# A new order of stages on all five engines of an eight-core graph and slice-mixing kernel

## What was changed

Each engine's list is put in another order, in both halves. The multiset of stages on each engine is the same, and no instruction, wait or buffer is altered.

```diff
--- before.py
+++ after.py
@@ -84,19 +84,20 @@
 
 
 FIRST_ORDER = {
-    "tensor": """Hot-12 Hot-1 Hot-1 K1 A3 A4 Hot-7 A6 A7 A8 Hot-5 Warm-0 P0-0 Warm-1 Warm-2 A14 A15 Hot-2 H-0 A3' H-1 Y-0 H-2 A4'
-        A6' Y-1 A18 A7' A8' A19 H-3 Y-2 H-4 Y-3 H-5 A14' Y-4 A15' H-6 Y-5 H-7 Y-6 H-8 Y-7 H-0' Y-8 A18' H-1' A19' Y-0'
-        H-2' Y-1' C3 H-3' C4 H-4' Y-2' H-5' Y-3' C6 Y-4' C8 H-6' Y-5' H-7' Y-6' H-8' C12 Y-7' Y-8'""",
-    "scalar": """K0 A3 E6 A6 A7 A10 A14 A15 P5-0 A16 H-0 H-1 A3' H-2 E6' A6' M0 P3-0 A18 A7' P6-0 P5-1 A10' H-3 H-4 P3-1 H-5 A14'
-        P2-0 A15' P4-0 A16' H-6 H-7 H-8 P6-1 H-0' A18' H-1' P5-2 H-2' M0' C3 H-3' H-4' C6 P3-2 C7 H-5' C8 H-6' P5-3 H-7'
-        H-8' C12 P6-2 P6-3""",
-    "gpsimd": """P1-0 P1-1 P1-2 P1-3 K0 A1 P0-0 P1-4 W-0 A12 A1' W-1 W-2 P1-5 W-3 P5-0 W-4 W-5 A12' P0-1 P6-0 W-6 W-7 W-8 P5-1 C1
-        C10 P6-1 P5-2 Z0 P5-3 P0-2 P4-0 P6-2 P6-3""",
-    "vector": """K0 A0 A1 A2 A4 K1 A5 A4' W-0 A7 A9 A11 B11 A12 A0' A13 W-1 W-2 A15 A16 A1' P1-0 A17 A2' P1-4 L-0 R-0 W-3 L-1 A5'
-        R-1 P1-1 W-4 L-2 A7' A9' M2 W-5 T-0 T-1 A11' P3-0 L-3 B11' A12' T-2 L-4 A13' W-6 W-7 T-3 L-5 C4 A16' A15' T-4
-        W-8 L-6 A17' T-5 L-7 T-6 R-0' L-8 R-1' T-7 L-0' T-8 C0 P1-2 L-1' M2' C1 T-0' C2 P1-3 L-2' L-3' P3-1 C5 P2-0 L-4'
-        T-1' T-2' C7 T-3' L-5' T-4' C9 C10 L-6' T-5' C11 L-7' T-6' L-8' C12 T-7' T-8'""",
-    "sync": """K0 W-0 K1 K2 W-1 K3 W-2 P5-0 P0-0 W-3 P6-0 P6-1 P5-1 W-4 P1-0 W-5 W-6 W-7 W-8 P5-2 P6-2 P5-3 P7-0 P1-1 P6-3""",
+    "tensor": """Hot-12 Hot-1 Hot-1 Hot-7 K1 A3 A4 A6 A7 A8 Hot-5 P0-0 Warm-0 Warm-1 A14 A15 Warm-2 Hot-2 H-0 A3' H-1 Y-0
+        H-2 A4' A6' Y-1 A18 A7' A8' A19 H-3 Y-2 H-4 Y-3 H-5 A14' Y-4 A15' H-6 Y-5 H-7 Y-6 H-8 Y-7 H-0' Y-8 A18'
+        H-1' Y-0' H-2' A19' Y-1' C3 H-3' C4 H-4' Y-2' Y-3' C6 H-5' Y-4' C8 H-6' Y-5' H-7' Y-6' H-8' C12 Y-7' Y-8'""",
+    "scalar": """K0 A3 E6 A6 A7 A10 P5-0 P3-0 A14 A15 P2-0 A16 H-0 H-1 A3' H-2 E6' A6' A18 M0 A7' P6-0 P5-1 A10' H-3 H-4
+        P3-1 H-5 A14' P4-0 A15' A16' H-6 H-7 H-8 P5-2 H-0' H-1' A18' M0' H-2' P6-1 P3-2 C3 H-3' H-4' C6 P6-2 C7
+        H-5' C8 H-6' H-7' H-8' P5-3 C12 P6-3""",
+    "gpsimd": """P1-0 P1-1 P1-2 P1-3 K0 A1 P0-0 P1-4 W-0 A12 A1' W-1 W-2 P1-5 P5-0 W-3 W-4 W-5 A12' P6-0 P0-1 W-6 W-7 W-8
+        P4-0 C1 P5-1 P6-1 P6-2 P5-2 C10 Z0 P0-2 P5-3 P6-3""",
+    "vector": """K0 A0 A1 A2 K1 A4 A5 A7 W-0 A9 P1-0 A11 B11 A12 W-1 P1-1 A13 P1-4 A4' A0' A15 A16 A1' A17 C4 W-2 A2' L-0
+        L-1 R-0 P1-2 P1-3 P3-0 A5' R-1 W-3 W-4 L-2 A7' A9' M2 T-0 T-1 A11' W-5 L-3 B11' A12' T-2 L-4 A13' T-3 W-6
+        L-5 A16' A15' W-7 W-8 T-4 A17' L-6 T-5 L-7 R-0' T-6 L-8 P3-1 R-1' T-7 L-0' T-8 C0 C1 L-1' C2 M2' T-0'
+        L-2' L-3' T-1' C5 L-4' T-2' T-3' C7 P2-0 L-5' T-4' C9 L-6' T-5' C10 L-7' C11 T-6' L-8' C12 T-7' T-8'""",
+    "sync": """K0 K1 K2 W-1 W-0 P5-0 K3 P0-0 P6-0 P6-1 P1-0 W-2 P5-1 W-4 W-3 W-5 W-7 W-6 P5-2 W-8 P7-0 P1-1 P5-3 P6-3
+        P6-2""",
 }
 
 POOL_BUILDS = 6
@@ -1011,20 +1012,27 @@
 
 
 LAST_ORDER = {
-    "tensor": """Fa-0 Keep-4 Fa-1 Keep-5 Fa-2 Keep-2 Fb-0 C3' Keep-2 C4' Fc-0 Fb-1 Fa-3 Keep-1 Ft-0 C6' Fc-1 Ft-1 C8' Keep-3 Fb-2 Keep-4 Ft-2 Keep-3 Fc-2 Fb-3 C12' Fc-3 Fa-0' DT Fa-1' X-0 Ft-3 Fa-2' Fb-0' X-1 Fb-1' X-2 Ft-0' Fc-0' X-3 X-4 Ft-1' Fa-3' DA Fb-2' Sm-0 Sx-0 Fc-1' Sx-1 Ft-2' Sm-1 Sx-2 Sx-3 Sm-2 Fb-3' Z-0 Ft-3' Fc-2' Z-1 Sa-0 Fc-3' Z-2 Sm-3 Sa-1 Sb-0 X-0' Z-3 Sb-1 Sc-0 Sa-2 DT' X-1' Sc-1 Sd-0 X-2' Se-0 Sb-2 X-3' Sa-3 Sc-2 X-4' Sd-1 DA' Sg-0 Sd-2 Se-1 Sx-0' Sm-0' Sb-3 Sx-1' Sx-2' Sa-0' Sm-1' Sc-3 Z-0' Sd-3 Se-2 Sg-1 Se-3 Sg-2 Sa-1' Sx-3' Sg-3 Sm-2' Sb-0' Z-1' Sa-2' Sb-1' Sc-0' Z-2' Sc-1' Sd-0' Sm-3' Sa-3' Sb-2' Se-0' Sd-1' Sg-0' Sc-2' Z-3' Sb-3' Se-1' Sd-2' Sc-3' Sg-1' Se-2' Sd-3' Sg-2' Se-3' Sg-3'""",
-    "scalar": """Fa-0 Fe-0 Fe-1 Fa-1 C3' Fa-2 Fc-0 Fe-2 C6' Fa-3 Ft-0 C7' Fe-3 Ft-1 Fc-1 C8' Ft-2 Fc-2 C12' Fc-3 Fa-0' Fe-0' DT
-        Fe-1' Fa-1' X-0 Ft-3 Xs-0 Fa-2' X-1 De X-2 Ft-0' Fe-2' Fc-0' Xs-1 Xs-2 X-3 X-4 Ft-1' Xs-3 DA Xs-4 Fa-3' Fe-3'
-        Sx-0 Sx-1 Ft-2' Sx-2 Sx-3 Fc-1' Ft-3' Fc-2' Z-0 Z-1 Fc-3' Z-2 X-0' Z-3 Sq-0 Sc-0 DT' Xs-0' Sc-1 Sq-1 X-1' Sd-0
-        X-2' Se-0 Xs-1' Sc-2 Xs-2' X-3' De' X-4' Sd-1 Xs-3' DA' Xs-4' Sq-2 Sx-0' Sx-1' Se-1 Sx-2' Sq-3 Sd-2 Sc-3 Sd-3
-        Se-2 Se-3 Z-0' Sx-3' Sq-0' Z-1' Sc-0' Sc-1' Sd-0' Z-2' Sq-1' Se-0' Sc-2' Sd-1' Z-3' Sq-2' Se-1' Sq-3' Sc-3'
-        Sd-2' Se-2' Sd-3' Se-3'""",
-    "gpsimd": """C1' Fe-0 Fe-1 Fe-2 Fe-3 C10' Fe-0' Fe-1' Pd-0 Fe-2' Fe-3' Sb-0 Pd-1 Sb-1 Pd-2 Pd-3 Sq-0 Sb-2 Sb-3 Sq-1 Sq-2 Sq-3
-        Sb-0' Pd-0' Pd-1' Pd-2' Sb-1' Pd-3' Sb-2' Sq-0' Sb-3' Sq-1' Sq-2' Sq-3'""",
-    "vector": """C0' C1' Fa-0 Wz-0 C2' C4' Fa-1 Fe-0 Wz-1 Fe-1 Fb-0 Fa-2 C5' Fc-0 Fb-1 Fa-3 C7' Fe-2 Fe-3 Fb-2 C9' Fc-1 C10' C11'
-        Fc-2 Fb-3 C12' Fc-3 Fa-0' DT Fa-1' D1 Fe-0' Fe-1' X-0 Fb-0' D2 Fb-1' X-1 Fa-2' X-2 Fe-2' Fc-0' D3 X-3 X-4 Fa-3'
-        Fb-2' Sm-0 Fe-3' Sm-1 Sm-2 Fc-1' Fb-3' Fc-2' Sa-0 Fc-3' Sm-3 Sa-1 Sy-0 Sy-1 X-0' DT' Sc-0 Sa-2 Sc-1 D1' X-1'
-        X-2' Sy-2 D2' Sc-2 X-3' D3' X-4' Sg-0 Sa-3 Sm-0' Sy-3 Sm-1' Sc-3 Sa-0' Sg-1 Sg-2 Sg-3 Sa-1' Sy-0' Sm-2' Sy-1'
-        Sc-0' Sa-2' Sc-1' Sm-3' Sa-3' Sy-2' Sg-0' Sc-2' Sy-3' Sc-3' Sg-1' Sg-2' Sg-3'""",
+    "tensor": """Keep-4 Fa-0 Fa-1 Keep-5 C3' Keep-2 Keep-2 Fb-0 Fa-2 C4' Keep-1 Fc-0 Fb-1 C6' Fa-3 Ft-0 Fc-1 Ft-1 C8' Fb-2
+        Fc-2 Ft-2 Keep-3 Keep-4 Fb-3 Keep-3 C12' Fc-3 Ft-3 Fa-0' DT Fa-1' X-0 X-1 Fa-2' Fb-0' X-2 Fb-1' Fc-0' X-3
+        Ft-0' X-4 Ft-1' Fa-3' DA Fb-2' Fc-1' Sm-0 Sx-0 Sx-1 Ft-2' Sx-2 Sm-1 Sx-3 Fb-3' Z-0 Fc-2' Ft-3' Z-1 Sm-2
+        Sa-0 Fc-3' Z-2 Sa-1 Sm-3 Sb-0 DT' Z-3 X-0' Sb-1 Sa-2 Sc-0 X-1' X-2' Sc-1 Sd-0 X-3' Se-0 Sa-3 Sb-2 Sd-1
+        Sc-2 X-4' DA' Sg-0 Sd-2 Sb-3 Se-1 Sm-0' Sx-0' Sx-1' Sc-3 Sa-0' Sg-1 Sd-3 Se-2 Sm-1' Sa-1' Se-3 Sm-2' Sg-2
+        Sx-2' Sx-3' Sg-3 Z-0' Sb-0' Z-1' Sb-1' Sa-2' Sc-0' Z-2' Sc-1' Sd-0' Sb-2' Se-0' Sm-3' Sa-3' Sg-0' Sc-2'
+        Z-3' Sd-1' Sb-3' Se-1' Sd-2' Sc-3' Sg-1' Se-2' Sd-3' Sg-2' Se-3' Sg-3'""",
+    "scalar": """Fa-0 Fe-0 Fe-1 C3' Fa-1 Fa-2 Fc-0 C6' C7' Fa-3 Fe-2 Ft-0 Fe-3 Fc-1 Ft-1 C8' Fc-2 Ft-2 C12' Fc-3 Fe-0'
+        Fa-0' DT Fa-1' Ft-3 X-0 Fe-1' X-1 Xs-0 Xs-1 Fa-2' X-2 Fe-2' X-3 De Ft-0' Fc-0' Xs-2 X-4 Ft-1' Fa-3' DA
+        Xs-3 Xs-4 Fe-3' Sx-0 Sx-1 Ft-2' Fc-1' Sx-2 Sx-3 Fc-2' Ft-3' Z-0 Fc-3' Z-1 Sq-0 Z-2 Z-3 X-0' DT' Sc-0 X-1'
+        Xs-0' Sq-1 X-2' Sc-1 Xs-1' Sd-0 Se-0 Xs-2' X-3' De' Sd-1 Sc-2 Xs-3' X-4' Sq-2 DA' Xs-4' Sd-2 Se-1 Sc-3
+        Sq-3 Sx-0' Sd-3 Se-2 Se-3 Sx-1' Sx-2' Sx-3' Z-0' Z-1' Sc-0' Sc-1' Sq-0' Sq-1' Sd-0' Se-0' Z-2' Z-3' Sq-2'
+        Sc-2' Sd-1' Sq-3' Se-1' Sc-3' Sd-2' Se-2' Sd-3' Se-3'""",
+    "gpsimd": """C1' Fe-0 Fe-1 Fe-2 Fe-3 C10' Fe-0' Fe-1' Fe-2' Sb-0 Fe-3' Pd-0 Pd-1 Sb-1 Pd-2 Sb-2 Pd-3 Sq-0 Sq-1 Pd-0'
+        Sb-3 Sq-2 Sq-3 Pd-1' Sb-0' Sb-1' Pd-2' Pd-3' Sq-0' Sb-2' Sq-1' Sq-2' Sb-3' Sq-3'""",
+    "vector": """C0' Wz-0 C1' Fa-0 C2' Fe-0 Fa-1 C4' Wz-1 Fe-1 Fb-0 Fa-2 C5' Fc-0 Fb-1 C7' Fa-3 Fe-2 Fc-1 Fe-3 Fb-2 C9'
+        C10' Fc-2 C11' Fb-3 C12' Fc-3 Fa-0' DT Fa-1' D1 Fe-0' X-0 Fe-1' X-1 Fb-0' Fa-2' D2 Fb-1' X-2 Fe-2' X-3
+        Fc-0' D3 X-4 Fa-3' Fb-2' Sm-0 Fe-3' Fb-3' Fc-1' Fc-2' Sm-1 Sm-2 Sa-0 Fc-3' Sm-3 Sy-0 Sa-1 DT' X-0' D1'
+        Sc-0 Sy-1 X-1' Sa-2 Sc-1 X-2' D2' Sy-2 X-3' D3' Sc-2 Sa-3 Sg-0 X-4' Sy-3 Sc-3 Sm-0' Sa-0' Sm-1' Sg-1 Sg-2
+        Sg-3 Sa-1' Sm-2' Sy-0' Sy-1' Sc-0' Sa-2' Sc-1' Sy-2' Sg-0' Sm-3' Sa-3' Sc-2' Sy-3' Sc-3' Sg-1' Sg-2'
+        Sg-3'""",
     "sync": """Cs DA Cs' DA' Sg-0 Sg-1 Sg-2 Sg-3 Sg-0' Sg-1' Sg-2' Sg-3'""",
 }
 
```

## What the kernel has to compute

```python
x = x + elu(graph_attention_0(layernorm(x), adj))            # "A" stages
h = layernorm(x)                                             # 64 nodes, 128 features a graph
x = x + shared_ffn(h) + sum(top2_mask * expert_ffn_e(h))     # 1 shared and 8 routed FFNs, 128 -> 512 -> 128: "H", "L", "Y", "T"
x = x + gelu(graph_attention_1(layernorm(x), adj))           # "C" stages, softmax over the other axis
h = layernorm(x)
fx, xm = h @ W_fx.T + b_fx, h @ W_x.T + b_x                  # 8 heads of 64
sw = softmax((xm @ W_slice.T + b_slice) / temperature)       # "Fa", "Fe"
st = einsum("bhnc,bhng->bhgc", fx, sw) / (sw.sum(2) + 1e-5)  # "Fb", transposed in "Fc"
ot = hydra(st)   # in-projection ("Z", "X", "DT"), conv of 3 taps, two-way scan ("Sa"), gate, rms norm, out-projection ("Sd")
x = x + einsum("bhgc,bhng->bhnc", ot, sw) @ out_w.T + out_b  # "Se", "Sg"
```

## Baseline

| | before |
|---|---|
| time, median of 3 (lowest to highest) | 320.87 us (319.75 to 321.16) |
| span of the profiled execution, slowest of 8 cores | 318.2 us (314.7 to 318.2) |
| PE busy | 290.8 us, 91% |
| DVE busy | 240.3 us, 76% |
| ACT busy | 204.1 us, 64% |
| POOL busy | 100.0 us, 31% |
| second program half begins | about 146.8 us |

### One profiled run, no edit

The page is one execution under the profiler, slowest core; times in us unless marked ns, Lnnn a source line. Parts: engine busy times, 40 slices in busy tenths (PEclk is TensorE's granted clock), DMA queues, the critical chain, the costliest instruction groups (busy, mean ns, idle before and its releaser), DMA issues.

```text
span 318.2 us, 7439 instructions; the slowest of 8 cores (314.7 to 318.2 us)
## 1 busy us (share of the span) xinstructions
PE 290.8 (91%) x2881; PEld 190.3 (60%) x2919; DVE 240.3 (76%) x608; ACT 204.1 (64%) x359; POOL 100.0 (31%) x113
## 2 busy tenths in 40 slices
PE   7696998998999999997798799999999999999996
PEld 3453664775767668774375355585565465766564
DVE  5287858997988686987987799983979974599420
ACT  1407999999999999995266366885156564323331
POOL 5423724275001000564305032140090225543210
PEclk9989797999999999999999799999999999999999
DMA  6840872204200000100000000000000000000000
GB/s 140 196 148 0 207 236 68 66 7 170 77 2 2 0 3 3 34 2 2 0 0 3 2 0 19 3 8 0 2 1 19 0 7 12 16 10 3 8 12 16
DMA packets 8618, 12.00 MB, mean 38 GB/s; under 512 B 3771, under 2 KB 5317, under 8 KB 8582
## 3 DMA queue, kind: packets, MB, share of 16 engines
q1 hardware_dynamic: 8582, 11.51, 13.2%
HBM read 10.62 MB, written 0.52 MB: 35 GB/s over the span
## 4 chain that ended last, share of the span: by engine, by line
PE 32%; DVE 12%; issue 5%; POOL 2%; ACT 1%; SPq 1%; DMA 1%; ACTq 0%; POOLq 0%; DVEq 0%
PE banks L1066 6%; PE banks L1067 6%; PE banks L1065 5%; PE banks L1251 2%; PE banks L1294 2%; PE banks L1308 2%; POOL swbd L1432 1%; PE banks L1231 1%; PE banks L1268 1%; PE banks L1200 1%; DVE cv L1557 1%; DVE rowmax_d L1465 1%; SPq L1650 1%; PE banks L1130 1%; DVE em_d L1470 1%
## 5 line engine op out<-in xcount | busy, mean ns | idle before, releaser
L651 ACT ACTIVATE g_hi<-banks,b 128x512 bf16<-128x512 f32 x72 | 51.1, 710 | 3.4 <-PE banks L531 3.0
L752 DVE TENSOR_TENSOR g_lo<-banks,g_hi 128x512 bf16<-128x512 f32 x72 | 46.4, 683 | 9.1 <-ACT banks L652 8.8
L542 PE MATMUL banks<-w_hi,g_hi 128*128 128x128 bf16 x288 | 49.2, 219 | 0.5 <-DVE g_lo L752 0.5
L652 ACT ACTIVATE banks<-banks,b 128x512 f32<-128x512 f32 x72 | 49.5, 688 | 0.0
L544 PE MATMUL banks<-w_hi,g_lo 128*128 128x128 bf16 x288 | 49.2, 219 | 0.0
L543 PE MATMUL banks<-w_lo,g_hi 128*128 128x128 bf16 x288 | 49.2, 219 | 0.0
L542 PEld LDWEIGHTS banks<-w_hi,g_hi 128*128 128x128 bf16 x288 | 28.1, 98 | 2.2 <-DVE g_lo L752 0.7
L530 PE MATMUL banks<-h2lo,w_hi 128*128 128x512 bf16 x72 | 28.5, 396 | 1.0 <-issue 0.3
L543 PEld LDWEIGHTS banks<-w_lo,g_hi 128*128 128x128 bf16 x288 | 28.1, 98 | 1.5
L531 PE MATMUL banks<-h2hi,w_lo 128*128 128x512 bf16 x72 | 28.6, 397 | 0.0
L544 PEld LDWEIGHTS banks<-w_hi,g_lo 128*128 128x128 bf16 x288 | 28.1, 98 | 0.0
(11 more groups left out here) (301 smaller groups left out, 706.1 us busy)
## 6 DMA issues: line engine op xcount, KB each, us to landing
w_stage<-in_experts SPq DMA_DIRECT2D x9, 512.0 KB, 4.3
inw_stage<-in_in_wT SPq DMA_DIRECT2D x4, 584.0 KB, 5.4
wo_stage<-in_hy_outT SPq DMA_DIRECT2D x4, 256.0 KB, 6.1
X<-in_x SPq DMA_DIRECT2D x2, 256.0 KB, 4.4
out_x<-X SPq DMA_DIRECT2D x8, 64.0 KB, 1.6
adj_a<-in_adj SPq DMA_DIRECT2D x1, 256.0 KB, 3.3
W_x<-in_W_x SPq DMA_DIRECT2D x1, 256.0 KB
adj_c<-in_adj SPq DMA_DIRECT2D x1, 256.0 KB, 6.0
```

The source lines that it names most:

```text
L542: pe.matmul(out, m.g_hi[e % 3][:, k, tok(t)], m.w_hi[:, e, d], start=(k == 0), stop=False)
L651: act.activation(m.g_hi[e % 3][:, k, :], psH[k][:], ACT.Gelu, bias=bias)
L652: act.activation(psH[k][:], psH[k][:], ACT.Gelu, bias=bias).then_inc(c.gelu, 1)
L752: dve.tensor_tensor(m.g_lo[e % 3][:, k, :], psH[k][:], m.g_hi[e % 3][:, k, :], ALU.subtract).then_inc(p.lo, 1)
```

## On the chip

Change in run time: +0.93%.

The changed kernel took 323.92 us (median of 20 runs, 321.87 at best) where the kernel before, run beside it, took 320.72 us. The ratio is 1.0093, with a 95% interval of 1.0072 to 1.0115: about 3.0 us more. The profiled execution has a span of 320.7 us instead of 318.2 us; PE (TensorE) is busy for 291.9 us instead of 290.8 us, DVE (VectorE) for 243.4 instead of 240.3. Nothing in these sums says where 3 us went.

The account below looks back on a forecast made before the run. PE, busy for 290.8 of 318.2 us with its work untouched, was taken as the bound, so only its idle time and clock could move. 320.9 + 1.0 (opening) - 2.0 (behind the middle) = 319.9 us, between 316.5 and 323.3.

Parts of the forecast that it names:

- The gain behind the middle: Behind the middle, a low part in DVE's wait for GpSimd's root and closer slice stages take back 2.0 us idle.
- The loss in the opening: In the opening, fillers and weight stages placed ahead of the chain cost tenths each; PE restarts 1.0 us later in sum.
- The full stretches between: From 60 to 145 us and 182 us to the last output, PE is nearly full; reordering other engines changes little.
- The way to the other side: Opening: PE restarts later, clock stays low for two microseconds of work more, DVE binds behind the middle; 323 us, slower 0.25.

## Looking back

### Why the prediction was wrong

The change took the kernel from 320.7 to 323.9 us; forecast was 319.9 us, between 316.5 and 323.3. The main cause, as measured: the new order of the first program half costs 6.6 us and the new order of the second gives 3.7 us back. The second half alone ran at 0.9886 of before and all of the change at 1.0093; the difference, 2.07% of 320.7 us, is put down to the first half, whose new order never ran alone. Of the 6.6 us, 3.5 lie in three moves of the opening put back together (the order of PE, which is TensorE, up to the first expert; the load of slab 0; two weight stages of DVE, which is VectorE), 2.7 in the place of the late weight slabs, and about 0.5, less than the runs can tell, in the rest. By the intervals each of these shares is uncertain by 1.2 to 1.5 us.

- **The gain behind the middle.** The forecast took 2.0 us back, since a low part was put into the wait for GpSimd's root and the slice stages moved together. The mechanism was right, the size off: with the new order in the second half alone the kernel ran at 0.9886 of before, 3.65 us less. DVE's wait for the root fell from 1.12 to 0.53 us and the last low part of group 0 came 1.44 us earlier, so the idle time taken back there is near the 2.0 us forecast. The other half arose between 200 and 298 us: PE's lead over the kernel before grew from 1.7 to 3.5 us where the forecast had seen nearly full stretches of PE and expected little. That step failed too, in the kernel's favour; what made this part stays open.
- **The loss in the opening.** The forecast put PE's restart 1.0 us later, some tenths for each move. This term was mis-sized: the three moves measured 3.5 us. The first expert matmul went from 27.4 to 30.9 us on the mean of the cores. The forecast read the pieces of DVE's list and not the list of loads: slab 0 was issued at 4.1 us before and behind the small loads at 9.4 us after, and DVE stood up to 3.8 us for it. It also added the pieces, and they don't add. With PE's opening put back the kernel took 1.0 us less, with overlapping intervals, and the first expert matmul came 1.9 us earlier; with slab 0 loaded early alone it gained nothing (1.0141 of before), since DVE then waited for PE instead (2.3 us on core 6); with two weight stages moved behind the normalisation nothing that can be told apart; with all three back 3.5 us, and the first expert matmul stood at 27.6 us. What the forecast did not look at is how busy PE is ahead of 17 us: from 10 to 17 us it went from 5.2 to 3.3 us of 7 on the mean of the cores, with seven fillers moved out of this stretch, and the clock then fell on all eight cores by 17 us. With the three moves back it was 5.0 us. That this idle time is what let the clock fall agrees with the runs (with PE busy for 3.3 to 3.6 us of those 7 the mean clock from 16 to 32 us was 0.67 to 0.72, with 4.4 us 0.83, with 5.0 us 0.89), but none of them changes it alone, so it is not shown.
- **The full stretches between.** The forecast said that from 60 to 145 us nearly every stretch of PE is full and a new order of the other engines changes little there. This step failed, and it alone turns the sign of the forecast's sum: 1.0 + 2.7 - 2.0 is a loss of 1.7 us, not a gain of 1.0. (The opening at its measured 3.5 us would turn it as well.) A full stretch says that the old order fed PE, not that any order does. With the cast of slab 8, an addition and the router's sums ahead of the low part of expert 6, PE stood 3.10 us near 80 us; with the slabs at their old places the kernel took 320.82 us, 0.84% (2.7 us) less than the whole change. The experts took about 1.6 us longer through the hole on cores whose clock stayed up, and 1 to 2 us more on the three where it fell.
- **The way to the other side.** The forecast named a late restart of PE after a longer pause, with the clock low behind it, 323 us, and gave slower by over 0.5% a chance of 0.25. The late restart and the low clock came, but this way was priced in the opening alone, with the stretch behind the middle staying as it was: the late slabs' 2.7 us and the second half's 3.7 us are not in it, so that the time came out near 323 us is in part luck. From 16 to 32 us the mean granted clock was 0.72 over the eight cores after and 0.92 before, and it was 0.89 on each core with the three moves back. At the hole PE stood idle and the clock then fell from 2.4 to 1.2 GHz on three of eight cores, while the same hole left it at 1.00 on the other five; with the slabs back it fell there on none. The Trainium skill, "TensorE: Matmul & The Clock Gate", section "HAM oscillation — how this bites in real kernels", describes this: a wait on which PE idles lets the gate throttle again, and the next work starts cold. The trace agrees on core 2: 3.10 us of idle time, and a clock of 0.70 in the 4 us that hold its end and what follows.
- **The slowest core.** The forecast counted on one core. In the profile after, cores with a mean clock of 0.989 took 315.6 to 316.8 us and the one with 0.973 took 320.7 us. Where a delay lowers the clock on some cores only, the time still shows it, since it is that of the slowest.

### What to carry to other kernels

When a list of stages is put in another order, follow each engine's first wait, and the order of the loads with them: a slab issued five microseconds later can hold a list that has other work ready behind it, though here that wait alone did not set the opening. A stretch in which the bound engine is full is a statement about the old order; look in the new one for what now stands ahead of the operation that feeds it. Undo moves in groups as well as singly, as a single one may only uncover the next wait, and on several cores read the granted clock of each.

### What the runs showed of the hardware

The clamp of the first attention's output (tensor with scalar, 128x512) took 1.92 us on DVE (VectorE) of core 2 of the changed kernel, while GpSimd worked on a weight slab's low part from 18.13 us for 2.12 us, and 0.43 us where the two did not overlap, as on core 2 of the kernel before. The Trainium skill, "SBUF — State Buffer", section "Who interferes with whom", says that the two engines share a pair of ports, and that while one holds it for a whole instruction an instruction of the other that needs the pair waits; it counts casts and tensor with scalar among those of DVE that can need it. The trace agrees: the clamp starts at 18.61 us and ends at 20.53 us, GpSimd's instruction ends at 20.25 us. How long the clamp takes goes by how late it starts within GpSimd's instruction. On core 7 of the kernel before:

```profile
16.57 2.13 POOL L429 TENSOR_TENSOR w_lo<-w_stage,w_hi 128x1024 bf16<-128x1024 f32 x1
17.93 1.05 DVE L807 TENSOR_SCALAR ez_a<-z_a 128x512 f32<-128x512 f32 x1
```

Here too the clamp ends 0.28 us behind GpSimd. The normalisation of group 1 (2.76 us for four instructions, 1.11 us elsewhere) has the same company, and so has the cast of slab 8 ahead of the hole near 80 us: 1.81 us instead of 0.69. An order that puts a cast of DVE beside GpSimd's split of another slab pays for it on DVE.

A fall of the clock differs from core to core in one execution of one program: the same hole of about 3 us in PE lowered it on cores 2, 3 and 5 of the changed kernel and on no other.
